# Layer norm, transposes and first projections of an attention layer placed among the last state-space steps

### What does this kernel compute?

```python
# state space: 256 heads h, 64 modes n, 512 positions l
dtA = (-exp(log_w_real) + 1j * w_imag) * exp(log_dt)[:, None]
h = 2 * real(einsum('chn,hnl->chl', C * (exp(dtA) - 1) / w, exp(dtA[:, :, None] * arange(512))))

# attention, 16 heads
Xn = (h - mean) * rsqrt(var + 1e-5) * ln_w + ln_b
Q, K, V = split(Xn @ W_in)                      # W_in 512 x 1536
Q, K = rope(Q), rope(K)                         # first half of each head's channels
out = softmax(Q @ K.T / sqrt(Dh)) @ V @ W_out + h
h = layernorm(out)

# FFN: three weights, each rounded by the mean of its absolute values
s = mean(abs(w)); wq = round(tanh(w / (s + 1e-8))) * arctanh(s)
h = layernorm(h + linear3(silu(linear1(h)) * linear2(h)))
```

### Which lines change?

Four things are done. (1) A class `Projection` now holds the norm's output, the transposed tokens and the projections' output, shared between the phases. Token tile 0 of item 0 has its statistics after step 4, its norm after step 5, its transposes after step 5 on PE, its high part after step 6; its Q product runs on PE between steps 6 and 7, and its K product behind step 7, after the partition sum of the first FFN weight. The norm of tile 1 is also done before the block boundary. (2) Coefficient groups 2 and 3 go from DVE to POOL, both behind step 3. (3) The high parts of the attention weights are made after steps 2 and 3 rather than 4 to 6, the low parts after steps 2 to 4 rather than 5 to 7, and the absolute sums of the first FFN weight after steps 5, 6 and 7. (4) The attention phase opens with straight-line code in place of an iteration c = -1: on DVE the rotation of tile 0 stands ahead of the low part and the projections of tile 1; two of the four roundings of the first FFN weight, and two of its tanh operations, go into iteration 0.

The core of the diff:

```diff
+    HIGH_ORDER = (1, 0, 2, 3, KD)
...
+EARLY_X, EARLY_Q, EARLY_K = (0, 0, 0), (1, 1, 0), (0, 0, 1)
...
     (state space, PE, in the loop over steps k)
+                    if k == 5:
+                        projection.transpose(pe, EARLY_X, 0, 0)
+                    if k == 6:
+
+                        attn.wait_high(pe, 3)
+                        for i in range(KD):
+                            pe.wait_ge(attn.lo[i], 1)
+                        pe.wait_ge(projection.ring_free[0], 1)
+                        projection.query_or_key(pe, EARLY_Q, 0)
+                pe.wait_ge(s_r, STEPS)
+                weights.sum_partitions(pe, 0)
+                projection.query_or_key(pe, EARLY_K, 1)
...
     (ACT)
-                    for i in {4: (0,), 5: (1,), 6: (2, 3, 4)}.get(k, ()):
+                    for i in {2: (1, 0), 3: (2, 3, KD)}.get(k, ()):
                         attn.high(act, i, i in (0, KD))
+                    for i in {5: (0, 1), 6: (2,)}.get(k, ()):
+                        weights.sum_abs(act, 0, i)
+                    if k == 6:
+                        projection.high(act, EARLY_X, 0)
+                weights.sum_abs(act, 0, 3)
                 attn.scale_value_bias(act)
-                weights.sum_abs(act, 0, 0)
-                weights.sum_abs(act, 0, 1)
...
     (POOL)
-                    for i in {5: (0,), 7: (4,)}.get(k, ()):
-                        attn.low(pool, i)
-                    if k == STEPS - 1:
+                    if k == 3:
+                        attn.low(pool, 0)
+                        coefficients(pool, L, 2)
+                        coefficients(pool, L, 3)
+                    if k == 4:
+                        attn.low(pool, KD)
+                    if k == 5:
                         first_norm.inverse_deviation(pool, 0, 0)
+                first_norm.inverse_deviation(pool, 0, 1)
...
     (DVE)
                     if k == 1:
                         attn.scale(dve)
-                        coefficients(1)
+                        coefficients(dve, L, 1)
+                        attn.scale_again(dve)
                     if k == 2:
+                        attn.low_of_scaled(dve, 1)
                         dve.wait_ge(s_quad, 4)
                         dve.wait_ge(s_r, k + 1)
                         conjugates(tt, ts, L, 1).then_inc(s_c, 1)
-                    if k in (3, 4):
-                        coefficients(k - 1)
+                        attn.low_of_scaled(dve, 2)
                     if k == 3:
-                        attn.scale_again(dve)
-                    if k == STEPS - 1:
-
-                        dve.wait_ge(s_x, B)
+                        attn.low_of_scaled(dve, 3)
+                    if k == 4:
+                        to_tokens(0, 0)
+                        to_tokens(0, 1)
+                        dve.wait_ge(s_x, 1)
                         first_norm.statistics(dve, 0, 0)
-                    for i in {5: (1,), 6: (2,), 7: (3,)}.get(k, ()):
-                        attn.low_of_scaled(dve, i)
-                    if k == PER_TILE + 1:
-                        to_tokens(0)
-                to_tokens(1)
+                    if k == 5:
+                        first_norm.normalise(dve, 0, 0, projection.xh[:, 0, :])
+                    if k == 6:
+                        projection.low(dve, EARLY_X, 0, 0)
+
+                dve.wait_ge(attn.bias_out, 3)
+                projection.out(dve, EARLY_Q, 0)
+                to_tokens(1, 0)
+                dve.wait_ge(s_x, 3)
+                first_norm.statistics(dve, 0, 1)
+                to_tokens(1, 1)
+                first_norm.normalise(dve, 0, 1, projection.xh[:, 1, :])
+                weights.invert(dve, 0)
+                projection.out(dve, EARLY_K, 1)
...
     (attention phase, opening on DVE)
+                rotate(dve, opening, 0, a_rope[0], 0)
+                projection.low(dve, opening.of("F", 1), 0, 1)
+                projection.out(dve, opening.of("E", 2), 2)
+                projection.out(dve, opening.of("E", 3), 3)
+                rotate(dve, opening, 1, a_rope[1], 0)
+                weights.round(dve, 0, 0)
+                low_parts(dve, -1, 1)
+                values_out(-1, 0)
+                weights.round(dve, 0, 1)
...
     (iteration c, ACT)
-                    for i in range(weights.QUARTERS):
-                        if c == 0:
-                            weights.sum_abs(act, 1, i)
-                    for i in range(weights.QUARTERS):
-                        if c == 0:
-                            weights.squash(act, 1, i)
+                    if c == 0:
+                        weights.squash(act, 0, 2)
+                        weights.squash(act, 0, 3)
+                    if c < B:
+                        for i in range(weights.QUARTERS):
+                            weights.sum_abs(act, c + 1, i)
```

More of the change, by code:

```diff
@@ L312, in scale_value_bias, with three @@
         act.activation(self.bias[:, 2, :], self.bias[:, 2, :], ACT.Identity, scale=self.unv[:].bitcast(F32)).then_inc(self.bias_out, 1)
-def s4d_phase(nc, ps, X, mats, io, weights, attn, first_norm, spare, spare_too):
+def three(pe, out, lhs, rhs):
+    (ah, al), (bh, bl) = lhs, rhs
+    for k in range(KD):
+        pe.matmul(out, ah(k), bh(k), start=(k == 0), stop=False)
+        pe.matmul(out, ah(k), bl(k), start=False, stop=False)
+    for k in range(KD):
+        ins = pe.matmul(out, al(k), bh(k), start=False, stop=(k == KD - 1))
+    return ins
@@ L321, in s4d_phase @@
+EARLY_X, EARLY_Q, EARLY_K = (0, 0, 0), (1, 1, 0), (0, 0, 1)
+def s4d_phase(nc, ps, X, mats, io, weights, attn, first_norm, projection, ident16, spare, spare_too):
     HC = 32
@@ L444, in _ @@
                 attn.load(sp)
+                projection.load(sp, io, ident16)
                 for i in range(2):
@@ L718, in powers, with to_tokens @@
                     tt(table[:, h], ph, decay[:, h], ALU.mult).then_inc(s_pow, 1)
[L720 to L732, removed]
+                def to_tokens(t, c):
+                        dve.wait_ge(s_mm, PER_TILE * (t + 1))
                         src = ps[:, 4 * t:4 * t + 2, :].rearrange("p k (i b w c) -> p c w b (k i)", b=NY, w=NW, c=B)
@@ L861, in __init__ @@
                 self.at = uses(cur, nxt, nn, prev)
[L863 removed]
+                self.first = 1 + sum(len(uses(*flags)) for at, flags in ITERATIONS if at < c)
             def of(self, *use):
[L866 to L867 removed]
+                n = self.first + self.at[use]
+                return RING0 + n % 2, n % 2, n // 2
         last_outputs_in = Ring(B, *dict(ITERATIONS)[B])
[L871 to L875 removed]
         def bank16(bank):
@@ L908, in direct @@
             return c == B - 1
+        opening = Ring(-1, *dict(ITERATIONS)[-1])
         def run(eng, it):
-            for c, flags in ITERATIONS:
+            for c, flags in ITERATIONS[1:]:
                 it(c, *flags)
@@ L932, in _ @@
                 pool.wait_ge(a_set, 1)
-                first_norm.inverse_deviation(pool, 0, 1)
+                low_parts(pool, -1, 0)
+                front.arctanh.start(pool, slice(0, 1))
+                front.arctanh.halve(pool, slice(0, 1))
+                for t in range(TT):
+                    first_norm.inverse_deviation(pool, 1, t)
                 def it(c, cur, nxt, nn, prev):
@@ L977, in it @@
                         sum_keys(3)
-                    if nn and cur:
+                    if nn:
                         for t in range(TT):
                             first_norm.inverse_deviation(pool, c + 2, t)
-                    if nxt and cur:
+                    if nxt:
                         low_parts(pool, c, 1)
[L983 to L988, removed]
                     if c == 1:
@@ L1003, in _ @@
             def _(pe):
[L1004 to L1029, removed]
@@ new lines, in values @@
+                def values(c, t):
+                    if t == 1:
+                        pe.wait_ge(a_vout, 2 * (c + 1) + 1)
+                    projection.product(pe, V_BANK, t, 2).then_inc(a_v, 1)
+                projection.transpose(pe, opening.of("F", 1), 0, 1)
+                pe.wait_ge(ring_free[1], 2)
+                projection.query_or_key(pe, opening.of("E", 2), 2)
+                projection.query_or_key(pe, opening.of("E", 3), 3)
+                pe.wait_ge(projection.tables, 2 * 16)
@@ L1039, in it @@
+                for i in range(4):
+                    stacks(-1, opening, i)
+                values(-1, 0)
+                for i in range(4, 8):
+                    stacks(-1, opening, i)
+                values(-1, 1)
+                for t in range(TT):
+                    projection.transpose(pe, opening.of("X", t), 1, t)
                 def it(c, cur, nxt, nn, prev):
@@ L1085, in it @@
                         if nxt and j in (3, 5, 7):
[L1086 to L1091, removed]
+                            projection.query_or_key(pe, r.of("E", j // 2 - 1), j // 2 - 1)
                         if c == 1 and j == 5:
@@ L1107, in it @@
```

(42 more changed lines are left out.)

324 lines of the change are left out of this document (170 added, 154 removed).

### What does the profiler show before the change?

How to read it: one execution, slowest core, us unless ns; L and a number is a source line. 1 busy time by engine, 2 the same in 40 slices (tenths; PEclk the granted TensorE clock), 3 DMA queues, 4 the chain that set the end, 5 groups by cost and what they waited for, 6 DMA issues and landing times. The chain is left out here.

```text
span 285.3 us, 5406 instructions; the slowest of 8 cores (280.9 to 285.3 us)
## 1 busy us (share of the span) xinstructions
PE 193.4 (68%) x2062; PEld 100.7 (35%) x2062; DVE 225.9 (79%) x365; ACT 183.9 (64%) x252; POOL 181.1 (63%) x327
## 2 busy tenths in 40 slices
PE   0296248454442789768985998649588786979872
PEld 0142126331341234543541654324244333434430
DVE  3699997999698227975989686999478898898883
ACT  2887584070983493988796869268366688487830
POOL 2588997487854008887685897778844756553610
PEclk9998557975755678895996899956979979899997
DMA  6982140000254605370002777100000000001001
GB/s 120 308 318 107 60 165 8 5 0 2 85 215 131 193 0 188 116 287 0 0 0 26 271 237 238 44 0 2 0 2 1 1 0 2 0 0 39 1 37 75
DMA packets 7514, 23.42 MB, mean 82 GB/s; under 512 B 1584, under 2 KB 1584, under 8 KB 6320
## 3 DMA queue, kind: packets, MB, share of 16 engines
q1 hardware_dynamic: 7488, 23.08, 24.5%
HBM read 19.67 MB, written 1.05 MB: 73 GB/s over the span
## 5 line engine op out<-in xcount | busy, mean ns | idle before, releaser
L1898 PE MATMUL ps<-w,wi_hi 128*128 128x512 f16 x128 | 30.8, 395 | 3.5 <-DVE f_vb L2020 1.8
L164 ACT ACTIVATE slot<-slot,w_inv 128x2048 f32<-128x2048 f32 x12 | 23.4, 1993 | 9.1 <-DVE w_inv L160 9.1
L1841 POOL TENSOR_TENSOR f_u3b<-f_vb,wi_hi 128x512 f32<-128x512 f32 x15 | 19.2, 1289 | 14.6 <-ACT f_q3b L1918 9.0
L506 PE MATMUL ps<-w 128*32 128x32 f32 x512 | 13.2, 227 | 19.3 <-DVE w L749 10.5
L1020 PE MATMUL ps<-wi_lo,xT_hi 128*128 128x512 f16 x48 | 21.7, 452 | 0.0
L1019 PE MATMUL ps<-wi_hi,xT_hi 128*128 128x512 f16 x48 | 21.5, 448 | 0.0
L506 PEld LDWEIGHTS ps<-w 128*32 128x32 f32 x512 | 12.3, 139 | 23.6 <-issue 14.5
L1898 PEld LDWEIGHTS ps<-w,wi_hi 128*128 128x128 f16 x128 | 12.5, 101 | 20.2 <-DVE f_vb L2020 2.8
L1351 DVE TENSOR_REDUCE mneg<-ps 128x4 f16<-128x1024 f32 x16 | 18.8, 1213 | 0.2 <-PE ps L1080 0.2
L1246 ACT ACTIVATE PT<-ps 128x1024 f32<-128x1024 f32 x16 | 15.5, 1020 | 5.0 <-PE ps L1144 5.0
L142 ACT ACTIVATE w<-slot 128x2048 f16<-128x2048 f32 x8 | 15.2, 1902 | 4.4 <-DMA slot<-L_ffn_w 4.4
(11 more groups left out here) (302 smaller groups left out, 649.6 us busy)
## 6 DMA issues: line engine op xcount, KB each, us to landing
slot<-L_ffn_w SPq DMA_DIRECT2D x12, 1024.0 KB, 7.1
slot<-L_attn_W_in SPq DMA_DIRECT2D x4, 768.0 KB, 11.0
f_re<-w SPq DMA_DIRECT2D x4, 288.0 KB, 2.7
f_im<-w SPq DMA_DIRECT2D x4, 288.0 KB, 3.1
slot<-L_attn_W_out SPq DMA_DIRECT2D x1, 1024.0 KB, 14.7
wi_hi<-L_ffn_g SPq DMA_DIRECT2D x1, 1024.0 KB, 7.2
out<-X SPq DMA_DIRECT2D x4, 256.0 KB, 2.0
small<-s4d_c SPq DMA_DIRECT2D x1, 512.0 KB, 5.7
```

Source lines behind the costliest of these rows:

```text
L164: act.activation(self.piece(i), self.piece(i), ACT.Tanh, scale=self.inv[:, w:w + 1]).then_inc(self.squashed, 1)
L506: ins = pe.matmul(ps[QUADRANT * e:QUADRANT * (e + 1), bank, col + lo:col + NY * NB], r1[:, b, hh].rearrange("p u v -> p (u v)"), src[:, hh ...
L1841: pool.tensor_tensor(u3[:, cols], v[:, cols], g3[:, cols], ALU.mult).then_inc(K["f_u3"], 1)
L1898: ins = pe.matmul(ps[:, 2 * i + j % 2, :], qT[:, t, i, k, :], wT[:, k, 512 * j:512 * j + 512], start=(k == 0), stop=(k == KD - 1))
```

### How long did it take before?

| | us |
|---|---|
| median of 3 runs (lowest to highest) | 287.33 (286.78 to 287.43) |
| the profiled execution, its own time | 287.06 |
| its span on the slowest core (all cores: 280.9 to 285.3) | 285.3 |
| busy: DVE / PE / ACT / POOL | 225.9 / 193.4 / 183.9 / 181.1 |
| last product of the state-space steps begins | 85.56 |
| first product of scores (item 0) begins | 126.16 |
| state-space steps 0 to 7, rough stretch | 40 to 86 |

### Faster or slower?

Change in run time: +1.2%.

The changed kernel takes 290.65 us (290.18 to 290.95, 4 runs) where the kernel before takes 287.36 us. The ratio is 1.0118, with a 95% interval of 1.0099 to 1.0137: it is slower by 3.3 us. The forecast was 280.5 us, with a range of 276 to 286.

The account below looks back on a forecast made before the run. The prediction took the opening, a chain where one engine mostly waits for another, as the time to cut: 287.3 - 7.5 (opening) + 1 (iteration 0), steps at zero, gives about 280.5 us, range 276 to 286.

Parts of the forecast that it names:

- an opening of 32 to 33 us: Between the last state-space products and the first scores: 40.3 us before, 32 to 33 us estimated, so 7.5 us less.
- state-space steps: The steps ahead of the opening should end about where they did: zero, plus or minus 3 us.
- 1 us more for iteration 0: Iteration 0 takes two roundings more, 1.2 us each on the vector engine; 1 us was charged.
- two groups of coefficients: During the steps the vector engine loses these, one with an addition stretched to 3.3 us, and gains a norm and low part.
- this projection: The Q projection between steps 6 and 7 on the tensor engine delays the last products by up to 3 us.
- The strongest way to a slower time: GpSimd stalls steps 5 us or more, Q adds 3, early weight sums block the scalar engine: 289 us; chance of slower 0.09.
- the rotation of tile 0: In the opening, about 4 us of it moves onto the vector engine ahead of tile 1's outputs.
- the rest: Everything else shifts as it is, since the FFN weights' deadlines shift too; no time was charged.

### Why was the prediction wrong?

The forecast had three terms: an opening of 32 to 33 us in place of 40.3 us, worth 7.5 us; state-space steps that end where they did, 0 plus or minus 3 us; and 1 us more for iteration 0. It gave the sum as 280.5 us (the terms as written add up to 280.8); 290.65 us were measured.

**The step that failed: the state-space steps were set at no change.** They ended 9.8 us later (the last transposes at 98.2 in place of 88.4 us, median of the cores). This is the main cause of the slower time: the other terms, told below, add up to 6.1 us less (-11.0, +3.9 and +1.0). The part of it that the runs single out is the weight preparation that was moved ahead of step 3. On the vector engine 6.7 us of scales and low parts of 3.3 and 1.8 us went in front of step 3, which began at 64.0 in place of 52.4 us. Put alone on the kernel before, the early preparation delayed step 3 by 11.1 us and the end of the steps by 4.4 us, and made that kernel 1.7 us slower, at a ratio of 1.0069 (1.0031 to 1.0107). With the preparation put back behind step 3 and all the early norm, transposes and projections kept, step 7 began 9 us earlier, the steps ended 3.7 to 4.1 us earlier, and the kernel took 290.1 us where on the same chip the changed one took 292.4 us and the kernel before 288.5 us. So on that chip the preparation is about half of the loss, by addition and by removal.

The forecast had no term for this preparation. For the vector engine it set two groups of coefficients against a norm and a low part of the tokens, as work over all steps, and did not ask what was moved in front of which step. All engines meet at each step (the products of a step need four operands, and the buffers of a step are free two steps later). The stretch of the vector engine from step 3 to step 7 did get shorter, 25.3 in place of 28.9 us, but that gives back 3.6 of the 11.6 us in front of it.

The other part of the 9.8 us stays when the preparation is put back. With the preparation put back, step 7 began 1.0 to 1.5 us earlier than in the kernel before, and still the steps ended 4.9 to 5.8 us later: there the vector engine waited 5.46 us for the Q projection, which the tensor engine could begin only at 85.04 us, since GpSimd ended its step 6 at 82.9 us behind a low part. The forecast had allowed up to 3 us for this projection and had set it against a gain on the vector engine.

**The stretched scales.** The scales took 3.0 us on most cores of the kernel before, and the forecast gave their move no price. In their new place they took 6.7 us, since four of their nine operations were stretched by GpSimd's: they took 1.54, 1.56, 1.23 and 1.46 us, where they had taken 1.54, 0.23, 0.17 and 0.16 us. The cost of an operation was carried to a place where its neighbour is another.

**The new waits.** The forecast counted the norm and the low part of tile 0 as work, and gave them no wait. The norm had one of 5.65 us, since its reciprocal root stood on GpSimd behind two coefficient groups, a step, a low part of 4.08 us and another step; and the low part one of 2.08 us for a high part that stood behind a weight sum on the scalar engine. With the 4.08 us low part moved behind the root, step 7 began 2.4 us earlier and the steps ended 2.6 to 3.8 us earlier, though step 3 was as late as ever; the times of that kernel scattered too much to judge.

**The strongest way to a slower time** was named: GpSimd's row of low part and coefficient groups, plus the Q projection, plus blocked sums, 289 us. The time was near, the mechanism only half right, and so the nearness is in part luck. The steps did end late, by more than the 8 us that were named. But the coefficient groups on GpSimd help: back on the vector engine, step 7 began 2.6 us later (291.97 us, on a chip where the kernel before took 287.0 us, as for the next two). The Q projection between steps 6 and 7 helps too: behind step 7 it put off the first row maximum of the scores, which ends the opening, by 2.3 us (292.93 us). The conjugates, which feed GpSimd's groups, could stand 13 us earlier without any gain (291.18 us). And the early weight sums blocked nothing: no core's scalar engine waited for a transfer between 66 and 126 us, and the opening kept its gain.

**The opening** was right in kind and came out larger than forecast: 11.0 us shorter rather than 7.5 (37.1 to 26.1 us from the last transposes to the first row maximum). One of its costs was set too high: the rotation of tile 0, taken at about 4 us, took 2.1 us, since its operations no longer ran stretched. But 4.6 of the 11.0 us were lent: with the two tanh and rounding operations back in the opening and iteration 0 as it was, the opening took 30.7 us, iteration 0 59.9 us, and the whole 290.09 us on that same chip. **Iteration 0** was mis-sized: 1 us was charged for two roundings, and it took 3.9 us more (60.8 to 64.7 us). What cost was not the 1.2 us each but what hung on them: the second weight's quarters are loaded over the first one's, so the scalar engine waited 6.42 us for a transfer, and tanh operations of 2 us stood between exponentials. The forecast had let the rest shift as it is, since the deadlines of the weights shift too; this wait is what that left out.

The sum as measured, on the medians of the cores: +9.8 (steps), -11.0 (opening), +3.9 (iteration 0), +1.0 (behind), together +3.7 us, near the 3.3 us of the times.

What stays open: how the lateness of the steps divides among the scales and low parts on the vector engine, GpSimd's low part ahead of the root and the inserted norm and projection. The runs moved several of them at once: the one that put the preparation back also moved GpSimd's low parts, the high parts and the weight sums. With the preparation behind step 3 the kernel is still 0.59% (0.18 to 0.99) above the kernel before, although its first row maximum comes 5 us earlier. Iteration 0 took 65 to 66 us there, as in the changed kernel, and restoring it moves time rather than saves it; that these two add up was not run. The last 1.0 us, behind the copy of item 1's maxima, has no cause on record. The granted clock between 190 and 216 us was lower (0.74 to 0.82 on the eight cores, 0.80 to 0.88 before), but the same work lies 2.8 us later there: in the 29.7 us from that copy on, the clock was 0.76 to 0.82, and 0.77 to 0.84 before.

### What carries over to other kernels?

Before work is moved between the steps of a pipeline, find for each step what it waits for last, and price the new place, not the engine's total: what stands in front of a step that all engines meet at is paid there at once, and what is saved behind it gives back only a part (3.6 of 11.6 us here). Ask of each moved item what hangs on its end (here a one-element root, a transfer, a copy two engines away). And when a stage shrinks, check whether the next one grew by the same amount before the gain is booked: 4.6 of 11.0 us here.

### What did the runs show of the hardware?

Operations that are short in themselves can take up to nine times as long when GpSimd works beside them. The changed kernel's timeline of DVE, and under it that of POOL at the same time:

```profile
46.93 1.54 DVE L264 TENSOR_SCALAR w_bits<-norm 128x2 int32<-128x2 int32 x1
48.50 0.17 DVE L265 TENSOR_SCALAR w_fld<-w_bits 128x2 int32<-128x2 int32 x1
48.71 1.56 DVE L266 TENSOR_SCALAR w_sc<-attn_ln,w_fld 128x4 f32<-128x4 f32 x1
...
50.36 0.15 DVE L269 TENSOR_SCALAR unv<-w_fld 128x1 int32<-128x1 int32 x1
```

```profile
46.89 1.55 POOL L750 TENSOR_TENSOR w<-ga,f_re 128x768 f32<-128x768 f32 x1 [0.69 <-DVE ga L503]
48.69 1.55 POOL L752 TENSOR_TENSOR first_of_third<-gb,f_im 128x768 f32<-128x768 f32 x1 [0.25 <-ACT gb L643]
50.20 1.55 POOL L750 TENSOR_TENSOR w<-ga,f_re 128x768 f32<-128x768 f32 x1
```

An operation on two or four elements took 1.54 and 1.56 us where it began within 0.04 us of a GpSimd operation of 1.55 us, and ended with it; one that fell into the gap at 48.5 us took 0.17 us. The operation of the first line took 0.17 us too on four cores of other runs. In the same way a norm operation of 0.55 us took 4.11 us beside a low part of 4.07 us, and a coefficient operation of 0.56 us took 4.31 us. It goes the other way too: GpSimd's first coefficient operation took 2.40 us beside a low part on the vector engine and 0.95 us alone. The Trainium skill, in "SBUF — State Buffer", section "SBUF: two separate sides", says that the two engines share a pair of ports as "an exclusive lock, not a bandwidth split", held for the whole instruction. By that rule a short operation costs what is left of its neighbour's; the durations here agree with it, to 0.1 us in the lines of 1.54 and 1.56 us. The same page's section "Who interferes with whom" names tensor-scalar operations whose operands meet certain conditions, and tensor-tensor ones with both inputs in SBUF, among those that contend with GpSimd. The rows agree: these are the kinds that stretched, and not every tensor-scalar operation did. The one of one element per partition at 50.36 us took 0.15 us in the middle of a GpSimd operation, and this one and its neighbour took 0.14 or 0.15 us on every core of every run.

For the same reason a place beside a busy GpSimd costs more than the kernel before shows. The scales took 3.0 us there and 6.7 us here, and that is more than half of the 11.6 us that the changed kernel has in front of step 3.
